# A transformer layer on eight cores: the last four score tiles in twos, and another order of the first K and Q sums

### Which function is being tuned?

```
q, k, v = split_heads(x @ wq + bq), split_heads(x @ wk + bk), split_heads(x @ wv + bv)   # 8 heads of 48
scores  = einsum('bhqd,bhkd->bhqk', q, k) * 48**-0.5 + adj[:, None, :, :]
ctx     = einsum('bhij,bhjd->bhid', softmax(scores), v)        # heads joined again: [b, 512, 384]
h       = rmsnorm(x + ctx @ wo + bo, alpha1, gamma1)           # alpha * x * rsqrt(mean(x*x) + 1e-6) + gamma
ff      = silu(h @ w1 + b1) @ w2 + b2                          # 384 -> 1536 -> 384
out     = layernorm(x + rmsnorm(h + ff, alpha2, gamma2))
```

### What was edited?

The X units of steps 28 to 31 are dealt out in twos: steps 28 and 30 have two each, 29 and 31 none. TensorE and VectorE take their units from `units_at`; ScalarE still takes one exponential pair a step, and its copy of the last context (`groups_at`) comes at step 31 in place of 32. The last gamma addition of the first batch goes from the end of step 28 to a place between the mask additions of X units 28 and 29. In the first K and the first Q tile, the nine products stand in another order in their three parts.

```diff
+X_ALONE = {LAST_STEP - KC + i: slice(LAST_STEP - KC + i, LAST_STEP - KC + i + 2) if i % 2 == 0 else slice(0, 0) for i in range(KC)}
+
+
 def units_at(s):
+    if s in X_ALONE:
+        return X_UNITS[X_ALONE[s]]
     return M_UNITS[max(s + M_AHEAD, 0):max(s + M_AHEAD + 1, 0)] + (X_UNITS[s:s + 1] if s >= 0 else [])
@@ VectorE
                             dve.tensor_tensor(probs[:, x_no % PROB_SLOTS, h, :], score_ps[u % 2][h][:], adj_k[:, i, :], ALU.add)\
                                .then_inc(scores_read, 1)
+                        if x_no == SQUARE_AT[QT - 1] + 2:
+                            add_gamma(dve, 0, QT - 1)
...
-                if s == SQUARE_AT[QT - 1] + 2:
-                    add_gamma(dve, 0, QT - 1)
@@ TensorE
-                    product_by_part(bank[:], by_chunk if (i, b) == (0, 0) else [
+                    k_first = [by_chunk[0], by_chunk[1][:2], by_chunk[1][2:] + by_chunk[2]]
+                    q_first = [[(None, [(wh[:, 0, cols], hi[:, 0, :]), (wh[:, 0, cols], lo[:, 0, :])])],
+                               [(w_lo_there, [(wl[:, 0, cols], hi[:, 0, :])]), (None, [(wh[:, 1, cols], hi[:, 1, :]), (wl[:, 1, cols], hi[:, 1, :])])],
+                               by_chunk[1][2:] + by_chunk[2]]
+                    product_by_part(bank[:], (k_first if kind == "K" else q_first) if (i, b) == (0, 0) else [
                         [(x_hi[c], [(wh[:, c, cols], hi[:, c, :])]) for c in range(DC)], by_x_lo, by_w_lo], parts, qk_done)
```

### Where does the old version spend its time?

The page is one execution under the profiler, slowest core; times in us unless marked ns, Lnnn a source line. Parts: engine busy times, 40 slices in busy tenths (PEclk is TensorE's granted clock), DMA queues, the critical chain, the costliest instruction groups (busy, mean ns, idle before and its releaser), DMA issues.

```text
span 251.4 us, 3706 instructions; the slowest of 8 cores (250.4 to 251.4 us)
## 1 busy us (share of the span) xinstructions
PE 242.7 (97%) x1299; PEld 182.1 (72%) x1299; DVE 186.9 (74%) x410; ACT 122.5 (49%) x235; POOL 73.9 (29%) x95
## 2 busy tenths in 40 slices
PE   8999999999999999999999999999999999999990
PEld 8667746665556664665545788899999888899990
DVE  4498697788768989979995798968576687517554
ACT  4553487536465665748698546641121233331111
POOL 3000364701010046234724430017833420066000
PEclk9999999999999999999999999999999999999997
DMA  5999520041332283222002335484100100000100
GB/s 131 267 266 261 152 38 4 8 134 24 96 104 61 38 195 92 70 65 63 1 4 64 130 100 156 138 173 146 69 31 31 34 33 0 0 3 23 39 31 31
DMA packets 14274, 20.79 MB, mean 83 GB/s; under 512 B 1454, under 2 KB 10160, under 8 KB 14256
## 3 DMA queue, kind: packets, MB, share of 16 engines
q1 hardware_dynamic: 13628, 18.39, 26.6%
q0 software_dynamic: 624, 2.17, 3.7%
q10 hardware_dynamic: 4, 0.00, 0.0%
HBM read 17.38 MB, written 1.57 MB: 75 GB/s over the span
## 4 chain that ended last, share of the span: by engine, by line
PE 90%; DVE 5%; DMA 2%; ACT 1%; issue 1%; SPq 0%; DVEq 0%
PE fill_ps L955 26%; PE score_ps L955 14%; PE score_ps L1047 14%; PE fill_ps L1116 12%; PE ctx_ps L1061 11%; PE ctx_ps L1116 7%; DMA h_rows<-in_L_gnn_wq_dram 2%; PE fill_ps L1018 1%; DVE probs L816 1%; DVE score_ps L806 1%; PE fill_ps L1024 1%; PE fill_ps L1011 1%; PE fill_ps L965 1%; PE score_ps L965 1%; DVE wql L754 0%
## 5 line engine op out<-in xcount | busy, mean ns | idle before, releaser
L668 ACT ACTIVATE probs<-probs 128x512 f32<-128x512 f32 x64 | 38.7, 630 | 28.0 <-DVE probs L816 27.6
L806 DVE CUSTOM_DVE_ANT_0 score_ps<-score_ps,adj_q 128x512 f32<-128x512 f32 x64 | 43.0, 713 | 11.5 <-PE score_ps L1047 11.2
L816 DVE TENSOR_TENSOR probs<-score_ps,adj_k 128x512 f32<-128x512 f32 x64 | 41.1, 684 | 0.7 <-PE score_ps L1047 0.7
L1061 PE MATMUL ctx_ps<-probs,values 128*64 128x512 f32 x128 | 31.1, 606 | 0.0
L1047 PE MATMUL score_ps<-q_parts,k_parts 49*128 49x512 f32 x192 | 28.9, 405 | 0.5 <-DVE probs L816 0.4
L480 POOL TENSOR_TENSOR values<-values,gamma_b 128x384 f32<-128x384 f32 x8 | 8.2, 1020 | 69.5 <-ACT values L634 69.5
L1047 PEld LDWEIGHTS score_ps<-q_parts,k_parts 49*128 49x128 f32 x192 | 16.8, 185 | 6.8 <-DVE probs L816 4.0
L1116 PE MATMUL fill_ps<-w2h,acth 128*128 128x384 f32 x60 | 20.1, 335 | 0.0
L1116 PE MATMUL fill_ps<-w2h,actl 128*128 128x384 f32 x60 | 20.1, 334 | 0.0
L1116 PE MATMUL fill_ps<-w2l,acth 128*128 128x384 f32 x60 | 20.0, 334 | 0.0
L955 PE MATMUL score_ps<-xTh,w1h 128*128 128x512 f32 x48 | 19.0, 396 | 0.0
(11 more groups left out here) (173 smaller groups left out, 532.4 us busy)
## 6 DMA issues: line engine op xcount, KB each, us to landing
raw_ff<-in_L_gnn_w_dram SPq DMA_DIRECT2D x12, 384.0 KB, 3.4
adj_q<-in_adj_dram SPq DMA_DIRECT2D x8, 256.0 KB, 6.1
adj_k<-in_adjT_dram SPq DMA_DIRECT2D x8, 256.0 KB, 8.8
x_in<-in_xT_dram SPq DMA_DIRECT2D x6, 256.0 KB, 9.0
x_res<-in_x_dram POOLq DMA_DIRECT2D x2, 768.0 KB, 6.8
out_dram<-h_rows SPq DMA_DIRECT2D x8, 192.0 KB, 1.9
ctx_rows<-in_x_dram SPq DMA_DIRECT2D x1, 768.0 KB, 9.1
x_res<-in_x_dram SPq DMA_DIRECT2D x1, 768.0 KB, 4.6
```

What stands on the lines that cost most here:

```text
L668: act.activation(probs[:, slot, h, :], probs[:, slot, h, :], ACT.Exp).then_inc(exp_done, 1)
L806: dve.tensor_tensor_reduce(out=score_ps[u % 2][h][:], in0=score_ps[u % 2][h][:], in1=adj_q[:, i, :], scale=-1.0, scalar=BIG, op0=ALU.add, ...
L816: dve.tensor_tensor(probs[:, x_no % PROB_SLOTS, h, :], score_ps[u % 2][h][:], adj_k[:, i, :], ALU.add)\
L1061: last = pe.matmul(ctx_ps[HALF * h:HALF * (h + 1), :], values[:, b, kc, HEADS[pair][h], :], probs[:, x_no % PROB_SLOTS, h, :], start=(kc = ...
```

### How fast was the old version?

| | |
|---|---|
| median of 3 runs | 253.29 us (253.25 to 254.25) |
| time of the profiled execution | 253.22 us |
| its span, slowest core | 251.4 us (cores 250.4 to 251.4) |
| mean granted TensorE clock, by core | 0.993 to 0.997 |
| TensorE matmuls busy | 242.7 us, 97% |
| VectorE busy | 186.9 us, 74% |
| ScalarE busy | 122.5 us, 49% |
| GpSimd busy | 73.9 us, 29% |
| chain that ended last | TensorE 90%, VectorE 5%, DMA 2%, ScalarE 1% |

### What did the forecast say?

TensorE, busy for 97% of the span, was taken to bound the kernel at both places. The sum was 253.29 - 0.6 (start) - 0.1 (score tiles) = 252.6 us, range 251.9 to 253.6.

### What happened to the run time?

The edit cost 0.62% of the run time.

| | before | after |
|---|---|---|
| median, 20 runs each | 253.27 us (252.69 to 254.84) | 254.89 us (253.71 to 256.34) |
| ratio, 95% interval | | 1.0062 [1.0048, 1.0076] |
| span of the profiled execution by core | 250.4 to 251.4 us | 251.3 to 253.6 us |

The account below looks back on a forecast made before the run.

Parts of the forecast that it names:

- The start: First Q part: three matmuls fill the wait for the low half of the Q weights; up to 0.7 us, counted 0.6.
- The last four score tiles in twos: Score tiles: two joined pairs save 0.4 us; tile 29's scores, waiting for tile 27's mask, lose 0.3 us.
- Gamma: VectorE: gamma waits until 128.54 us and now holds tile 29's additions to 129.1 us, ending about when tile 31 needs them.
- That leaves 0.1 us net: Last score tiles: what remains of the 0.4 us saving after the 0.3 us loss, with gamma costing nothing more.
- The first Silu has over 1 us of room: ScalarE: the last context copy now precedes Silu's table load, claimed harmless because the first Silu has over 1 us spare.
- A way to the slower side: VectorE, held by gamma, delays tiles 29 to 31, transposed h and first Silu: 1.5 us, giving 254.2 us; slower: chance 0.09.

### Why was the prediction wrong?

The forecast was 252.6 us, a gain of 0.6 us at the start and 0.1 us in the last score tiles; measured were 254.89 us, ratio 1.0062. The main cause is ScalarE's last copy of the context, which the new steps moved ahead of the table load for Silu: with that copy alone put back behind the first Silu, the changed kernel took 253.92 us instead of 254.89. A second cause is VectorE's subtraction for the gathered context, which frees a PSUM bank: it costs 1.0 us in the last score tiles on every core, 14.43 us against 13.44. With both put back the kernel took 252.84 us.

- **The start: the mechanism held, its size did not.** Three matmuls do run in the wait for the low half of the Q weights, and a gain of 0.6 us was counted. The first score matmul came at 14.57 us before and at medians of 14.23 to 14.52 us in the six profiled kernels that have the new order: 0.05 to 0.34 us earlier. With the new order alone the kernel took 253.10 us against 253.33 (ratio 0.9982 [0.9964, 1.0000]). The term that was mis-sized is the wait itself. It was read from the core that had the longest, with 1.02 us from the first Q matmul to the one that waited. Over the eight cores that stretch was 0.32 to 1.02 us, 0.70 at the median, and about 0.31 us of it is the matmul's own time: 0.7 us could be filled on one core, 0.4 us at the median, nothing on one. On some cores a part went again behind it, as TensorE now came to the next K tile before its weights. On the slowest core of the changed kernel it waits there for ScalarE, and ScalarE had waited for the load:

```profile
11.13 0.93 ACT L584 ACTIVATE wkh<-h_rows 128x576 fp32r<-128x576 f32 x2 [1.28 <-DMA h_rows<-in_L_gnn_wk_dram]
...
12.12 0.97 PE L960 MATMUL fill_ps<-xTh,wkh 128*128 128x512 f32 x3 [0.48 <-ACT wkh L584]
```

- **The last four score tiles in twos: the net nearly right, its terms smaller.** A saving of 0.2 us for each of two joined pairs, less a wait of 0.3 us in the first, was forecast: 0.1 us net. Start to start on core 0, the second pair took 1.60 us, where its two tiles had taken 0.89 us each, so it saved 0.18 us. The first pair, with a wait of 0.18 us between its tiles, took 2.03 us against 1.79: it never ran as one block, and lost 0.24 us. With the bank freed in time the whole stretch took 13.41 us against 13.44, nearly nothing either way.
- **Gamma: no cost, as forecast, but for another reason.** The gamma addition, which waits for a product on GpSimd, was said to hold back tile 29's additions "now". They had stood behind gamma before too, and began at 129.10 us then and 1.15 us earlier, with the rest of the core, after. What the new place moved behind gamma was something else, the subtraction for the gathered context. With gamma in its new place and the subtraction ahead of it, the stretch took 13.41 us.
- **"That leaves 0.1 us net": the first step that failed.** The list of what now stands behind gamma on VectorE left out that subtraction, and TensorE's transposes of `ctx_raw` in the next step write the bank that it reads. It ended 0.8 us after TensorE was ready for them, and the stretch took 1.0 us more.
- **"The first Silu has over 1 us of room": the second and larger failure.** To the nearest instruction that needs it, the fourth up-projection tile, there is such room: on the slowest core of the changed kernel the first Silu ended at 142.05 us and that tile began at 143.98. The chain that ran out is longer: first Silu, VectorE's splits of activations and weight pieces in its program order, the slot of a weight piece, its load, ScalarE's rounding of that piece, and the sixth Silu behind it, which the ninth up-projection tile needs, 14 us after the first. Before, the sixth Silu ended 17.9 to 18.6 us after the first up-projection matmul and the ninth tile began at 19.5 us, so this chain had 0.9 to 1.6 us of room, and the first Silu came 2.0 us later. With the bank freed in time but the copy left early, TensorE waited 1.2 us there on the worst core, and the kernel took 255.31 us (1.0066), no less than the whole change. In the kernel before, with only the copy moved ahead of the table load, the first up-projection stage grew from 27.68 to 28.46 us and the time by a ratio of 1.0035; that was on a chip with spells of a lower clock, but these did not lengthen this stage on six of its eight cores.
- **A way to the slower side was named, with 254.2 us, but held unlikely.** It spoke of VectorE, held by gamma, being late for tiles, transposed rows and Silu. VectorE was late, but through a bank, and Silu was late through ScalarE's own order.

What the late Silu costs depends on a collision. GpSimd's additions of a bias to x_res begin when a load has landed, between 139 and 142 us, and VectorE's casts and subtractions from SBUF run slowly beside them. With these additions held back until VectorE was through, TensorE's wait for the sixth Silu was gone on all cores, although the first Silu was as late as before. That kernel took 0.9991 of the time of the kernel before [0.9979, 1.0002], on a chip with spells of a lower clock. On two of the eight cores of the changed kernel the additions began earliest, at 139.2 us, and there the stage took 27.69 and 27.70 us, as before; on the one where they began at 140.5 us with the first Silu at 141.4 it took 28.39 us.

The two losses overlap: beside the changed kernel with both orders put back, 1.1 us for the bank and 2.5 us for the copy when each stands alone, 2.1 us together. The price of the copy is not settled by that: moved alone in the kernel before, on the chip with the spells of a lower clock, it cost 256.07 - 255.10 = 1.0 us. Taking away the wait that the list of waits showed first, 0.8 us on every core, brought nothing until the other was gone as well.

A third part is a late loss on two cores of the changed kernel, 76.32 and 77.06 us against 75.98 from the first down-projection matmul to the last matmul. It goes with a late weight piece. In the six profiles without a lower clock, 48 cores, seven lost 0.15 to 1.08 us there, and these are the seven on which ScalarE began to round the last w2 piece latest, 1.81 us or less ahead of the first down-projection matmul. On the slowest core of the changed kernel that rounding waited 3.24 us for its load, against 0.67 on the same core before, and TensorE later waited 0.36 us for a Silu of the second batch. But one core also has this loss with only the new order of the first sums (76.76 us, after a wait of 3.57 us for the load), so it isn't owed to the two orders alone. Why the load came late was not isolated.

### What carries over to other kernels?

When a table of steps deals out the work, everything that asks for "the step after the last unit" moves with the units: list those places on every engine, and compare each engine's order before and after, before any time is counted. Room is measured along all that an instruction frees, banks and load slots too, and not to its nearest reader. When the removal of the largest wait brings nothing, look for a second chain of the same length behind it, and test each alone and both.

### What did the runs show of the hardware?

- **VectorE beside GpSimd.** While GpSimd added two operands in SBUF (1.3 us for each addition), VectorE's cast from SBUF took 1.08 and 1.24 us instead of 0.42, and its subtraction of two SBUF operands 1.39 instead of 0.69. Its subtraction with one operand in PSUM took 0.68 us with or without GpSimd. The Trainium skill says so too, in "SBUF — State Buffer", section "SBUF: two separate sides": VectorE in a two-port mode, or with two SBUF inputs while GpSimd reads SBUF, shares an exclusive lock with GpSimd, and whoever comes second blocks. The trace agrees with that rule, also in that the subtraction with one PSUM operand escapes it.
- **The table load.** It took 1.28 us, and the next activation began 0.01 us behind it, before and after. The Trainium skill, "ScalarE: Activation LUTs", section "What ACT_TABLE_LOAD costs", has 1283 ns for the load, as here, and about 1380 ns more for a drain; no such gap shows in front of or behind it here, and the measurement decides.
- **Joined score tiles.** From its start to that of the next product, a block of twelve score matmuls took 1.60 us and two blocks of six 0.89 us each: joining two tiles saves 0.18 us of TensorE, about the 0.2 us estimated, but only where no wait stands between them.
